# Splitting the modulation loads, statistics from raw tokens, a skewed first pass over four units, and seven half-width products per gate and up tile

**Profiler page.** One profiled execution on the slowest core, in us unless ns is written; L12 is line 12 of the kernel. 1 busy time (PEld: TensorE's weight loads), 2 busy tenths in 40 slices (PEclk: granted clock), 3 DMA queues, 4 the chain that ended last, 5 costly groups with the idle time before them and its releaser, 6 DMA issues.

```text
span 495.2 us, 5897 instructions; the slowest of 8 cores (491.3 to 495.2 us)
## 1 busy us (share of the span) xinstructions
PE 448.2 (91%) x2424; PEld 330.0 (67%) x2424; DVE 248.0 (50%) x395; ACT 179.7 (36%) x228; POOL 66.7 (13%) x45
## 2 busy tenths in 40 slices
PE   0389588978689999999999999999999999999997
PEld 0134122443468888888888878888888777788775
DVE  2899999497973456614356643343425332322100
ACT  2598777364572322214333222232424121221100
POOL 1357677142320000000000000000000000000000
PEclk9999987997899999999999999999999999999999
DMA  7999999999522222273322224323006334234000
GB/s 219 342 334 338 338 334 345 332 336 337 196 82 90 85 87 85 85 255 120 135 85 86 85 85 145 143 92 130 35 1 234 102 115 135 73 129 138 21 23 21
DMA packets 14140, 78.59 MB, mean 159 GB/s; under 512 B 1824, under 2 KB 1952, under 8 KB 10528
## 3 DMA queue, kind: packets, MB, share of 16 engines
q1 hardware_dynamic: 14112, 78.21, 46.7%
HBM read 76.10 MB, written 2.10 MB: 158 GB/s over the span
## 4 chain that ended last, share of the span: by engine, by line
PE 75%; DVE 8%; ACT 1%; issue 1%; DVEq 0%; ACTq 0%
PE ps L891 15%; PE ps L893 15%; PE ps L892 15%; PE ps L920 8%; PE ps L917 8%; PE ps L919 8%; DVE x_f L596 2%; PE ps L741 1%; PE ps L762 1%; DVE x_raw L638 1%; DVE xd L624 1%; PE ps L773 1%; DVE xd L609 1%; DVE w_lo L614 1%; DVE bn L473 1%
## 5 line engine op out<-in xcount | busy, mean ns | idle before, releaser
L891 PE MATMUL ps<-x_hi,w_hi 128*128 128x512 f32 x328 | 127.9, 390 | 0.8 <-DVE w_lo L614 0.8
L893 PE MATMUL ps<-x_hi,w_lo 128*128 128x512 f32 x328 | 127.6, 389 | 0.0
L892 PE MATMUL ps<-x_lo,w_hi 128*128 128x512 f32 x328 | 127.6, 389 | 0.0
L614 DVE TENSOR_TENSOR w_lo<-w_raw,w_hi 128x1024 fp32r<-128x1024 f32 x42 | 51.4, 1230 | 68.6 <-ACT w_hi L414 68.0
L891 PEld LDWEIGHTS ps<-x_hi,w_hi 128*128 128x128 f32 x328 | 61.6, 188 | 14.7 <-DVE w_lo L614 1.2
L892 PEld LDWEIGHTS ps<-x_lo,w_hi 128*128 128x128 f32 x328 | 61.6, 188 | 12.8
L893 PEld LDWEIGHTS ps<-x_hi,w_lo 128*128 128x128 f32 x328 | 61.6, 188 | 12.7
L920 PE MATMUL ps<-h_hi,d_lo 128*128 128x512 f32 (+1 forms) x176 | 69.3, 394 | 0.0
L917 PE MATMUL ps<-h_hi,d_hi 128*128 128x512 f32 x176 | 69.2, 393 | 0.0
L414 ACT CAST w_hi<-w_raw 128x1024 fp32r<-128x1024 f32 x43 | 45.1, 1054 | 64.0 <-DMA w_raw<-wgu 63.6
L741 PE MATMUL ps<-xt,unit 128*32 128x512 f32 x128 | 37.7, 723 | 32.4 <-ACT sq L361 32.0
(11 more groups left out here) (124 smaller groups left out, 414.5 us busy)
## 6 DMA issues: line engine op xcount, KB each, us to landing
wm<-wmod SPq DMA_DIRECT2D x12, 2048.0 KB, 18.7
w_raw<-wgu SPq DMA_DIRECT2D x42, 512.0 KB, 4.2
xt<-x SPq DMA_DIRECT2D x16, 1024.0 KB, 15.1
d_raw<-wdn SPq DMA_DIRECT2D x16, 704.0 KB, 4.8
out<-x_f SPq DMA_DIRECT2D x8, 256.0 KB, 4.3
w_raw<-wgn SPq DMA_DIRECT2D x1, 512.0 KB, 4.4
eye_t<-eye SPq DMA_DIRECT2D x1, 64.0 KB, 8.1
ct<-cT SPq DMA_DIRECT2D x1, 8.0 KB, 8.4
```

The source lines that it names most:

```text
L614: v.tensor_tensor(w_lo[m % W_RING][:], w_raw[m % W_RING][:], w_hi[m % W_RING][:].bitcast(F32), ALU.subtract).then_inc(w_done, 1)
L891: mm(bank, hi[:, w], x_hi[:, k, :], start=k == 0, stop=False)
L892: mm(bank, hi[:, w], x_lo[:, k, :], start=False, stop=False)
L893: ins = mm(bank, lo[:, w], x_hi[:, k, :], start=False, stop=k == KD - 1)
```

**Starting point.**

- time, median of 3 (us): 498.43 (498.32 to 499.01)
- profiled execution, span of the slowest core (us): 495.2
- PE / PE weight load busy: 448.2 us (91%) / 330.0 us (67%)
- DVE / ACT / POOL busy: 248.0 us (50%) / 179.7 us (36%) / 66.7 us (13%)
- chain that ended last: PE / DVE / ACT: 75% / 8% / 1% of the span
- DMA: 78.59 MB, 159 GB/s over the span

**Computes.**

```python
x = L0_attn_x                                     # (2, 2048, 1024), float32
mod = (silu(c) @ wmod).reshape(2, 6, 1, 1024)     # wmod: 1024 x 6144
sa, ca, ga, sb, cb, gb = (mod[:, i] for i in range(6))
ga, gb = (sign(g) * maximum(abs(g), 0.25) for g in (ga, gb))
h = layernorm(x) * (1 + ca) + sa
q = transpose(h, (2, 0, 1))                       # attention over the 2 batch entries, per feature
prob = softmax(einsum('lnc,lmc->lnm', q, q) / sqrt(2048))
x = x + ga * (h + transpose(einsum('lnm,lmc->lnc', prob, q), (1, 2, 0)))
h = layernorm(x) * (1 + cb) + sb
y = (silu(h @ W_gate.T) * (h @ W_up.T)) @ W_down.T   # 1024 -> 2752 -> 1024
x = x + gb * y
```

**Change tried.**

- Statistics: the pairs are no longer normalised. TensorE sums the raw tokens, raw squares and raw cross products with weights from the inverse deviations (prepared by GpSimd); constants are added afterwards. Only the core's own two pairs are normalised.
- Modulation: the twelve parts are cut and ordered otherwise: half vectors for the attention, which is worked out in two halves of the features, and four parts of a quarter each for the second norm's shift and scale. Short extra matmuls (keep_warm) stand between them. The last two parts (gb) are reduced on TensorE amid gate and up, not on VectorE.
- Second norm: sums of x and of x squared are taken together, and the mean is spread before the inverse deviation.
- First pass: tiles 0 and 1 (four units) are made together, skewed over the features; the last half tile follows.
- Gate and up, tiles 2 to 20 (19 blocks): the 2x2 block matrix of weights (gate, up by two halves of the features) times the 2x2 block matrix of inputs (two halves of the features by two batches of 256 tokens) is made by Strassen's algorithm in Winograd's form with 7 products of 4 x 3 matmuls, each 256 tokens wide, in place of 2 x 8 x 3 of 512. GpSimd forms the sums of raw weights and inputs; VectorE adds the partial results. Raw weight pairs have three slots, two for the last blocks.
- The down projection is as before but for its buffers and its start.

```diff
 NJ = NTILE // 2
+PLAIN = 4
+KQP = KH * P
+PRODUCTS = ("a11", "a12", "s2", "s1", "s3", "a22", "s4")
+NBLOCK = NTILE - 1 - PLAIN // 2
...
+    def pair_slot(g):
+        return g % 3 if g < THREE_SLOTS else 2 - g % 2
...
+    def x_side(x, k):
+        if x == "s2":
+            return t2_hi[:, k, :], t2_lo[k // 2][:, k % 2, :]
+        if x == "s3":
+            return t3_hi[:, k, :], t3_lo[:, k, :]
+        if x == "a22":
+            return t4_hi[:, k, :], t4_lo[:, k, :]
+        half, n = {"a11": (0, 0), "a12": (1, 0), "s1": (0, 1), "s4": (1, 1)}[x]
+        return x_hi[:, half * KH + k, batch(n)], x_lo[:, half * KH + k, batch(n)]
+    def bank_of(x, g):
+        return {"a12": 2, "s1": 4, "s4": 4}.get(x, 0) + g % 2
...
+            def load_row(g, row):
+                sp.dma_start(pair_raw[pair_slot(g)][:, row], wgu[2 * tile_of(g) + row]).then_inc(pair_loaded[pair_slot(g)][row], 16)
...
                 load_w(m)
+            load_part(FIRST_PART[G_B])
+            sp.wait_ge(att_done, KD)
+            load_part(FIRST_PART[G_B + 1])
+            for m in range(FIRST_UNITS, EARLY):
                 load_w(m)
+            for q in range(2, NQ):
+                load_part(FIRST_PART[G_B + q])
+            load_w(PLAIN)
+            load_row(0, 0)
+            load_row(0, 1)
+            sp.wait_ge(tile_done, 2)
+            for g in range(1, 3):
+                load_row(g, 0)
+                load_row(g, 1)
+            for g in range(3, NBLOCK):
+                sp.wait_ge(made["a12"], pair_before(g) + 1)
+                load_row(g, 0)
+                sp.wait_ge(made["s3"], pair_before(g) + 1)
+                sp.wait_ge(lo_done["a22"], pair_before(g) + 1)
+                load_row(g, 1)
+                for part, first in enumerate(GB_LOADED):
+                    if first <= g < first + NHALF:
+                        load_half(FIRST_G + part, g - first)
+            for v in range(NDOWN):
                 load_d(v)
                 if v >= D_RING and v % 2 == 0:
...
+            def coefs(i):
+                pool.wait_ge(inverted, i + 1)
+                means, inverse = mv[:, i, :, 0], pick[:, i, 0:NB, 0]
+                g.tensor_tensor(mean_r[:, i, :], means, inverse, ALU.mult).then_inc(mean_r_done, 1)
+                g.tensor_tensor(pick[:, i, NB:2 * NB, 0], inverse, inverse, ALU.mult)
+                g.tensor_tensor(pick[:, i, 4, 3:4], pick[:, i, 0, 0:1], pick[:, i, 1, 0:1], ALU.mult)
+                pool.wait_ge(mean_r_done, i + 1)
+                g.tensor_tensor(pick[:, i, 0:NB, 1], mean_r[:, i, :], inverse, ALU.mult)
+                for n in range(NB):
+                    ins = g.tensor_tensor(pick[:, i, n, 2:3], mean_r[:, i, 1 - n:2 - n], pick[:, i, n, 0:1], ALU.mult)
+                ins.then_inc(coefs_done, 1)
...
+            def x_combinations(k):
+                pool.wait_ge(raw_0, KH + k + 1)
+                pool.wait_ge(raw_1, KH + k + 1 - sum(d <= KH + k for d in DIRECT))
+                x11, x12 = x_raw[:, k, batch(0)], x_raw[:, k, batch(1)]
+                x21, x22 = x_raw[:, KH + k, batch(0)], x_raw[:, KH + k, batch(1)]
+                t2 = t2_raw[k // 2][:, k % 2, :]
+                g.tensor_tensor(t1_raw[:, k, :], x12, x11, ALU.subtract).then_inc(t_summed[0], 1)
+                g.tensor_tensor(t3_raw[:, k, :], x22, x12, ALU.subtract).then_inc(t_summed[2], 1)
+                pool.wait_ge(t_summed[0], k + 1)
+                g.tensor_tensor(t2, x22, t1_raw[:, k, :], ALU.subtract).then_inc(t_summed[1], 1)
+                pool.wait_ge(t_summed[1], k + 1)
+                g.tensor_tensor(t4_raw[:, k, :], x21, t2, ALU.subtract).then_inc(t_summed[3], 1)
+            def w_combinations(b):
+                slot, loads = pair_slot(b), 16 * pair_loads(b)
+                pool.wait_ge(pair_loaded[slot][1], loads)
+                if b >= 2:
+                    pool.wait_ge(made["s1"], b - 1)
+                g.tensor_tensor(raw_of("s1", b), quadrant(pair_raw, "a21", b), raw_of("a22", b), ALU.add).then_inc(summed["s1"], 1)
+                pool.wait_ge(pair_loaded[slot][0], loads)
+                pool.wait_ge(summed["s1"], b + 1)
+                if b >= 2:
+                    pool.wait_ge(made["s2"], b - 1)
+                g.tensor_tensor(raw_of("s2", b), raw_of("s1", b), raw_of("a11", b), ALU.subtract).then_inc(summed["s2"], 1)
+                pool.wait_ge(summed["s2"], b + 1)
+                if b >= 2:
+                    pool.wait_ge(made["s4"], b - 1)
+                g.tensor_tensor(raw_of("s4", b), raw_of("a12", b), raw_of("s2", b), ALU.subtract).then_inc(summed["s4"], 1)
+                g.tensor_tensor(raw_of("s3", b), raw_of("a22", b), raw_of("s2", b), ALU.subtract).then_inc(summed["s3"], 1)
+            for m in POOL_W_LO:
...
-            def normalise(i):
...
+            def squares(i):
+                x_wait(act, i)
+                if i >= SQ_RING:
+                    act.wait_ge(pair_summed, i - SQ_RING + 1)
+                s.activation(sq[i % SQ_RING][:], xt[x_slot(i)][:], ACT.Square).then_inc(sq_act, 1)
...
+                act.wait_ge(x2_done, k + 1)
+                s.activation(xsq[:, k, :], x_f[:, k, :], ACT.Square).then_inc(xsq_done, 1)
...
+            def cast(x, b):
+                if x[0] == "s":
+                    act.wait_ge(summed[x], b + 1)
+                else:
+                    act.wait_ge(pair_loaded[pair_slot(b)][int(x[1]) - 1], 16 * pair_loads(b))
+                if b:
+                    act.wait_ge(made[x], b)
+                s.copy(a_hi[x][:], raw_of(x, b)).then_inc(hi_done[x], 1)
...
+            for b in range(1, NBLOCK + 1):
+                more, ahead = b < NBLOCK, b + 1 < NBLOCK
+                if more:
+                    cast("s1", b)
+                    keep_p1(b)
+                    cast("s3", b)
+                    silu_first(b)
+                if b == 1:
+                    h_cast(0)
+                    h_cast(1)
+                if ahead:
+                    cast("a11", b + 1)
+                    cast("a12", b + 1)
+                if more:
+                    keep_u2(b)
+                    cast("a22", b)
+                silu_second(b - 1)
+                if ahead:
+                    cast("s2", b + 1)
+                if b == 1:
+                    plain_silu(NTILE - 1, 5, REST)
+                    h_cast(NTILE - 1, REST)
+                h_cast(tile_of(b - 1))
+                if more:
+                    keep_p5(b)
...
+            def centre(k):
+                v.tensor_tensor(xd[:, k, :], x_f[:, k, :], ps[:, MEAN, :], ALU.subtract).then_inc(centred, 1)
+            def scale_by_inverse(k):
+                dve.wait_ge(centred, k + 1)
+                v.tensor_tensor(xd[:, k, :], ps[:, RSTD, :], xd[:, k, :], ALU.mult).then_inc(xn_done, NB)
...
+            def low(x, b):
+                dve.wait_ge(hi_done[x], b + 1)
+                for reader in {"a11": ("s2",), "a12": ("s4",), "a22": ("s1", "s3"), "s1": ("s2",), "s2": ("s4", "s3")}.get(x, ()):
+                    dve.wait_ge(summed[reader], b + 1)
+                v.tensor_tensor(lo_of(x, b), raw_of(x, b), a_hi[x][:].bitcast(F32), ALU.subtract).then_inc(lo_done[x], 1)
+            def add_c11(b):
+                dve.wait_ge(made["a12"], b + 1)
+                dve.wait_ge(p1_kept, b + 1)
+                v.tensor_tensor(h_raw[:, tile_of(b), batch(0)], ps[:, bank_of("a12", b), 0:CC], h_temp[:, tile_of(b), batch(0)],
+                                ALU.add).then_inc(c11_done, 1)
...
+            def modulate_half(j, b):
+                group = group_of(j)
                 first, bank, n = FIRST_PART[group], ROWS[group], PART_COUNTS[group]
+                pe.wait_ge(wm_loaded[SLOT_OF_PART[j]][b], 16 * loads_of(j))
+                if group > G_B - 1 and b == 0:
+                    pe.wait_ge(rows_kept, group)
                 start = MAX_ROWS - NB - NB * (j - first)
+                for k in range(b * KH, (b + 1) * KH):
                     q = k % NQUARTER
+                    ins = mm(ps[q * QP:(q + 1) * QP, bank, :], silu_pad[:, k, start:start + QP], wm[SLOT_OF_PART[j]][:, k, :],
                              start=j == first and k < NQUARTER, stop=j == first + n - 1 and k >= KD - NQUARTER)
+                if b:
...
+            def keep_warm(n, bank=X_SUM):
+                for _ in range(n):
+                    mm(ps[:, bank, 0:P], eye_t, eye_t, start=True, stop=True)
...
             for k in range(KD):
+                pe.wait_ge(x2_done, k + 1)
+                ins = over_features(k, X_SUM, x_f)
+                if k == KD - 1:
+                    ins.then_inc(x_summed, 1)
+                pe.wait_ge(xsq_done, k + 1)
+                ins = over_features(k, SQUARE_SUM, xsq)
+            ins.then_inc(squares_summed, 1)
+            modulate_half(FIRST_PART[G_B], 0)
+            spread(MEAN, mean_f, means_kept)
+            modulate_half(FIRST_PART[G_B], 1)
+            spread(RSTD, rstd_f, inv_done)
+            turn_rows(G_B)
```

(156 more changed lines are left out.)

1156 lines of the change are left out of this document (670 added, 486 removed).

**Effect.** Change in run time: +9.3%.

The changed kernel takes 545.21 us (544.54 to 546.55, 5 runs) against 498.56 us (498.32 to 499.45, 5 runs) for the kernel before measured beside it: ratio 1.093, 95% interval 1.090 to 1.096. It is slower by 47 us where 32 us less was forecast. In the profiled execution (545.19 us) cores 0 to 3 took 530.4 to 540.0 us and cores 4 to 7 took 535.2 to 543.4 us, and the cores lie 9 to 13 us apart in every execution.

What follows compares the result with a forecast made beforehand. PE was taken as the bound from 145.3 us, transfers and the norms before that. The terms summed as 498.4 - 20 - 16 + 4 = 466 us, 8 times in 10 between 448 and 484.

Steps and rivals of the forecast that it cites:

- 20 us saved by seven narrow products per block: Gate and up: 84 matmuls of 256 columns replace 48 of 512; 19 blocks take 185 us instead of 205.
- 16 us by the front: Before gate and up: 5 us from four units done at about 140 us, plus 10.8 us for the two extra units.
- 4 us lost to waits: About 4 us come back: gb on PE, some waits at the first blocks and at the switch to the down projection.
- each engine's work fits into a block: Per block of 9.7 us, VectorE needs about 7.5 us and GpSimd's four sums about 5 us; both fit.
- The strongest counter-case named: Weight loads pace PE at 188 ns: 1596 matmuls take 300 us instead of 185, kernel near 581 us; slower 0.06.
- 0.116: Gate and up: the assumed time in us of one 256-column matmul, giving 9.7 us a block.
- Four units were done: First pass: four units done at about 140 us, where two were done at 145.3 us.

**Why the prediction was wrong.**

The prediction was 466 us, 448 to 484, from 20 us saved by seven narrow products per block, 16 us by the front, and 4 us lost to waits. The kernel took 545.2 us where the kernel before took 498.6. A block is one of the 19 tiles of gate and up that are made by seven products; a product is named by the quadrant (a11, a12, a22) or the sum (s1 to s4) of the weights in it, and GpSimd makes the sums.

- **The main cause: GpSimd's sums of weights slow VectorE, and VectorE's queue then holds up TensorE.** With these sums on 64 of 512 columns (the rest of them left out, the casts and low parts of three of the four reading another tensor of full size, order and waits as they were) the kernel took 480.9 us in place of 545.2: 64 us, 62.9 of them in the blocks (267.0 to 204.1 us). The prediction checked that each engine's work fits into a block, 7.5 us for VectorE and 5 us for GpSimd. That step failed: it took VectorE's durations from rows in which GpSimd did nothing. VectorE took 181.5 us in 19 blocks, 9.6 us each; with the narrow sums it took 137.8 us, 7.3 us each, just what was forecast. Low parts (the differences of raw and rounded weights) of 0.68 us took 1.45 to 1.69 us beside a sum.
- **It also asked the wrong question.** 9.6 us still fits beside 84 matmuls of 0.121 us (10.2 us). What did not fit is a chain: end of the product with s4, GpSimd's sum s4, the low part of a12, five more VectorE operations, the addition that releases the product with a22. It took 8.4 us where TensorE had four products, 5.8 us, to do. TensorE waited 45.5 us of the 267 us of blocks, 37.5 more than with narrow sums. The 4 us set aside for waits was the mis-sized term. The narrow sums shorten this chain twice: 2.7 us through VectorE's three operations beside a sum and 1.0 us through the sum s4 itself. By these durations VectorE's part alone takes it below the 5.8 us and the sum's part does not; this is an estimate, as no run separates them. With another order on VectorE and ScalarE and the sums left whole, the kernel took 550.1 us: the order alone was no cure.
- **A wait can be paid again in the clock.** On the slowest core each of the eleven waits of 2.0 to 3.4 us that recur with the blocks was followed by about 3.4 us at 0.50, and other stretches stood at 0.81; the same 1,614 matmuls were busy for 221.5 us, not 196.1. These 25.4 us were in no term of the sum. Half-microsecond rows put 43 us of busy time at 0.50 and 20 us at 0.81, an estimated 21 and 4 us of loss. Another core of the same execution had the same waits, but five of them were followed by no 0.50; it was busy for 211.0 us. Where TensorE was given filling matmuls and never idled, from 200 to 400 us, the rows show no 0.50. By the Trainium skill, *TensorE: Matmul & The Clock Gate* (Part 1: The HAM clock gate), activity releases a throttle that is otherwise on; the trace agrees in so far as the 0.50 came only behind idling and ended while TensorE worked.
- **The strongest counter-case named was false.** It said that a weight load of 188 ns would not hide behind 256 columns. With every matmul of gate and up from tile 1 on in the kernel before cut into two of 256 columns the kernel took 509.7 us, and 834 matmuls took 100 us: 0.120 us each. The counter-case had the direction right for a reason that was not there.
- **Seven products bring little even so.** They were to save 20 us. The new front with plain gate and up took 485.4 us, with seven products and narrow sums 480.9 us: 4.5 us. Tiles 2 to 20 take 211.4 us plain and 204.1 us with seven products, 8.0 us of which TensorE still waits, and the down projection behind them takes 3 us more (124.7 for 121.7 us). A matmul of 256 columns costs 0.120 to 0.1215 us, not 0.116 (8 us over 1,596 matmuls); that and the waits at the start and the end of the blocks ate most of the rest.
- **The front was right in kind, a little large.** 16 us were forecast and 12 measured, with plain gate and up behind it. Four units were done at 142.8 us in the changed kernel and at 144.8 us in that run, not at 140.

The steps between the measured kernels are -12 us for the front, -4.5 for seven products with narrow sums, and +64 for what the whole sums set off. They add up to the measured 47 us by the way they are taken (but for the 1.3 us between two measurements of the kernel before), so the sum is no proof of its own.

By the Trainium skill, *SBUF — State Buffer* (SBUF: two separate sides), VectorE with two SBUF inputs and GpSimd contend for one shared port pair, as an exclusive lock held for the whole instruction. The trace agrees: the operations with an operand in PSUM stay at 0.41 to 0.42 us beside a sum, and in the timeline of one block those with both operands in SBUF end 0.55 us (512 columns) or 0.28 us (256 columns) after the sum beside them has ended.

What stays open: what brings 0.81. The Trainium skill, *TensorE: Matmul & The Clock Gate* (Part 1: The HAM clock gate), names a third state of 13/16 (0.81) of the whole die for dense matmuls on three or more of its cores. The rows agree in the value, not in the condition: in its profile the kernel before runs dense matmuls on all eight cores at 1.00 from 160 to 470 us, and with the other order cores 4 and 5 stood at 1.00 beside cores 6 and 7 of the same die at 0.81. The kernel before has also been measured at 552 and 553 us with the four cores of one die at a mean of 0.81 to 0.84. Nor is a wait of 5.5 us at the switch to the down projection enough: with narrow sums and the other order all eight profiled cores ran the down projection at 0.81 behind it, but with whole sums and the other order six of eight ran it at 1.00 behind the same wait. With narrow sums three of the weight sums are replaced by other values; whether the values of the operands bear on the 0.81 was not measured. A kernel with whole sums on another engine, or with a slot more for s4, was not tried.

**What to carry to other kernels.**

Work that is moved to GpSimd is not free for VectorE: operations of VectorE with both operands in SBUF ended only after the GpSimd sum beside them, at 2.1 to 3.6 times their own duration, so cost them so before deciding that both fit. Where engines feed one another in a fixed order, add up the chain from the release of a slot back to the product that needs it, and compare it with the work that TensorE has in between; busy shares (here VectorE 59%, GpSimd 34%) do not show it. Count a recurring wait of TensorE of 2 us or more as up to 1.7 times its length (waits of 0.5 to 1.2 us cost no clock here), and look at the clock of the stretch before crediting fewer matmuls with their time.

**What the runs showed of the hardware that was not expected.**

- A VectorE multiplication of 256 columns with both operands in SBUF took 1.50 us beside GpSimd and 0.42 us without; the same width with an operand in PSUM took 0.41 us either way. VectorE and GpSimd took turns: GpSimd's sums of 1.29 us took 1.56 and 1.74 us when they ran into a VectorE operation.
- After one of the recurring waits of the changed kernel (2.4 us) the granted clock fell to 0.50 only after TensorE had resumed: it stood at 1.00 through 2.4 us of idling and for more than 1 us of work, then at 0.50 for about 3.4 us. Waits of the same 2.3 to 3.4 us were followed by 0.50 or not, even between cores of one execution: five of them on each of cores 1, 2 and 7 were not.
- With narrow sums and the other order, after a wait of 5.5 us, 3 us at 0.50 and some 5 us at 1.00, the clock went to 0.81 and stayed there for the whole down projection, some 135 us of a TensorE that was always busy; with narrow sums alone, after a wait of 2.9 us at the same place, it stayed at 1.00. The two kernels differ by 21.6 us. The longer wait is not the whole condition: with the other order and whole sums six of eight cores went on at 1.00 after 5.5 us.
- Where 0.81 parted the cores it did so by neighbouring pairs (0 and 1, 2 and 3, 4 and 5, 6 and 7): with the other order cores 4 and 5 had a mean of 0.97 and 0.98 beside 0.87 and 0.88 on cores 6 and 7, and with filling matmuls cores 4 and 5 stood at 0.81 from 200 to 300 us beside 1.00 on cores 6 and 7.
- A float32 matmul of 128 columns is recorded as two (17 x 20 filling matmuls as 680), a float32r one as one.
